# Two graph layers on one core: the last eight chunks of each group scaled on ScalarE

### What does this kernel compute?

```python
feat_all = jnp.einsum('ni,rhid->rnhd', inputs, conv_weights)
feat_src_e = feat_all[edge_type, edge_src]
feat_dst_e = feat_all[edge_type, edge_dst]
...
e = jax.nn.leaky_relu(el + er, negative_slope=LEAKY_SLOPE)
m = jax.ops.segment_max(e, edge_dst, num_segments=N_NODES)
ex = jnp.exp(e - m[edge_dst])
denom = jax.ops.segment_sum(ex, edge_dst, num_segments=N_NODES)
alpha = ex / denom[edge_dst]
h = jax.ops.segment_sum(alpha[..., None] * feat_src_e, edge_dst, num_segments=N_NODES)
```

### What was edited?

ScalarE scales chunks 24 to 31 of each group of 32, one activation for each chunk and head with that head's weight as a per-partition scale, in place, 32 in a group. In groups 1 to 30 they stand at the end of ScalarE's turn, behind the flipped block; in group 31 right behind the exponentials. VectorE does the first 24 chunks. The weights come from the four columns beside the rows, which VectorE has copied there. TensorE waits for the new semaphore `s_sa` ahead of pair 12; the counts of `s_sr` are adapted.

```diff
+BY_ACT = G - 8
...
+        def scaled_no(g, c):
+
+            return batch_no(g, c) + 1 - max(g - 1, 0)
...
                 for c in range(8, n, 8):
-                    scale_rows(g, c)
+                    if c < BY_ACT:
+                        scale_rows(g, c)
...
+            def scale_quarter(g):
+
+                ac.wait_ge(s_ef, g + 1)
+                rows_ = rows0(g)
+                for k in range(BY_ACT, G):
+                    for h in range(4):
+                        f = rows_[:, k, HD * h:HD * h + HD]
+                        ac.activation(f, f, ACT.Copy, scale=rows_[:, k, D + h:D + h + 1]).then_inc(
+                            *o.of(s_sa if (k, h) == (G - 1, 3) else None))
...
                 ac.activation(EX[0:R, :], ZR[0:R, :], ACT.Exp).then_inc(*o.of(s_xr))
+                if g == NG - 1:
+                    scale_quarter(g)
                 r = finished_in(g)
                 if r >= 0:
                     normed(r)
                     move_flipped(r)
+                if 0 < g < NG - 1:
+                    scale_quarter(g)
...
                     if q % 4 == 0:
-                        pe.wait_ge(s_oh if q else s_sr, batch_no(g, 2 * q) + 1)
-                        if q and g == NG - 1:
-                            pe.wait_ge(s_sr, batch_no(g, 2 * q) + 1)
+                        pe.wait_ge(s_oh if q else s_sr, batch_no(g, 2 * q) + 1 if q else scaled_no(g, 0))
+                        if 2 * q >= BY_ACT:
+                            pe.wait_ge(s_sa, g)
+                        elif q and g == NG - 1:
+                            pe.wait_ge(s_sr, scaled_no(g, 2 * q))
```

More of the change, by code:

```diff
@@ L373, in program @@
         s_sel = sem("s_sel")
+        s_sa = sem("s_sa")
         d_wj = sem("d_wj")
```

### Where does the old version spend its time?

How to read it: one execution, slowest core, us unless ns; L and a number is a source line. 1 busy time by engine, 2 the same in 40 slices (tenths; PEclk the granted TensorE clock), 3 DMA queues, 4 the chain that set the end, 5 groups by cost and what they waited for, 6 DMA issues and landing times.

```text
span 2721.3 us, 27607 instructions
## 1 busy us (share of the span) xinstructions
PE 1885.5 (69%) x8172; PEld 1402.3 (52%) x8172; DVE 1524.1 (56%) x3206; ACT 673.3 (25%) x1246; POOL 1994.4 (73%) x2108
## 2 busy tenths in 40 slices
PE   7993568788788788788788755655556555655555
PEld 6992455555556555455555443444444444444444
DVE  6755677777787787687778423233342333423333
ACT  3754314434433443443441200000000000000000
POOL 5866777777777777777777377777777777777775
PEclk9996778999998999899999878777887778777777
DMA  8556555665656556556563433333333333333333
GB/s 225 219 212 222 148 149 163 186 171 168 179 171 177 170 170 183 164 173 180 164 187 105 162 106 105 106 110 105 111 110 106 111 105 112 111 105 112 105 111 91
DMA packets 167121, 399.39 MB, mean 147 GB/s; under 512 B 49279, under 2 KB 75360, under 8 KB 159294
## 3 DMA queue, kind: packets, MB, share of 16 engines
q0 software_dynamic: 93920, 257.77, 34.5%
q1 hardware_dynamic: 73054, 139.85, 14.7%
HBM read 321.61 MB, written 75.86 MB: 146 GB/s over the span
## 4 chain that ended last, share of the span: by engine, by line
POOL 47%; PE 20%; issue 17%; DVE 12%; DMA 4%; ACT 1%; POOLq 0%; DVEq 0%; SPq 0%; ACTq 0%
POOL rows L899 32%; POOL Z L870 14%; PE PB L1933 7%; PE PB L1888 5%; PE PB L2070 4%; DVE Z L1411 3%; DMA Z<-tab,KI 3%; DVE ACC L1375 3%; PE PB L2028 1%; PE PB L2116 0%; DVE EV L1425 0%; PE PB L2012 0%; DVE E L1428 0%; POOL Z L824 0%; ACT H L1809 0%
## 5 line engine op out<-in xcount | busy, mean ns | idle before, releaser
L870 POOL DMA_INDIRECT Z<-tab,KI x996 | 949.6, 953 | 323.2 <-issue 281.2
L899 POOL DMA_INDIRECT rows<-tab,KI x938 | 888.0, 947 | 321.8 <-issue 285.5
L1951 PE MATMUL PB<-rows,oh 128*128 x1992 | 672.0, 511 | 502.2 <-DMA rows<-tab,KI 441.1
L1951 PEld LDWEIGHTS PB<-rows,oh 128*128 128x128 f32 x1992 | 517.1, 266 | 656.9 <-issue 551.0
L1383 DVE TENSOR_TENSOR ACC<-ACC,PB 128x256 f32 x498 | 209.5, 421 | 771.9 <-PE PB L1951 756.2
L1933 PE MATMUL PB<-Z,OHZ 128*128 128x260 f32 x1992 | 548.3, 426 | 15.0 <-DVE ACC L1375 12.6
L1933 PEld LDWEIGHTS PB<-Z,OHZ 128*128 128x128 f32 x1992 | 402.8, 212 | 105.6 <-DVE ACC L1375 25.3
L1411 DVE TENSOR_TENSOR Z<-Z,PB 128x2048 f32<-128x2048 f32 (+1 forms) x125 | 283.8, 2270 | 0.0
L1375 DVE TENSOR_TENSOR ACC<-ACC,PB 128x260 f32 x498 | 211.5, 425 | 36.8 <-PE PB L1933 20.4
L2070 PE MATMUL PB<-w,ht 128*128 128x512 f32 x448 | 218.5, 644 | 12.8 <-ACT ht L1814 12.8
L1868 ACT ACTIVATE ACC<-ACC 128x256 f32<-128x256 f32 x30 | 10.4, 406 | 767.3 <-DVE ACC L1383 767.3
(11 more groups left out here) (353 smaller groups left out, 1984.0 us busy)
## 6 DMA issues: line engine op xcount, KB each, us to landing
OHZ<-dlt SPq DMA_DIRECT2D x31, 1024.0 KB, 6.1
tab<-st SPq DMA_DIRECT2D x120, 256.0 KB, 3.6
tab<-Z SPq DMA_DIRECT2D x24, 1040.0 KB, 3.9
Z<-tab,KI POOLq DMA_INDIRECT x996
rows<-tab,KI POOLq DMA_INDIRECT x938, 2.7
TD<-typ SPq DMA_DIRECT2D x31, 256.0 KB
tab<-Z SPq DMA_DIRECT2D x5, 1024.0 KB, 7.1
xn<-xb SPq DMA_DIRECT2D x30, 128.0 KB, 3.1
```

What stands on the lines that cost most here:

```text
L870: pool.indirect_dma_start(rows0(g)[:, k, :], None, tab0, at).then_inc(d_fe[g % 2], 16)
L899: pool.indirect_dma_start(ROWS1[:, k:k + D], None, tab1, at).then_inc(d_r[c // 8 % (RING // 4)], 16)
L1951: last = pe.matmul(place1(v), OH1[:, v // 8 % 2, 2 * (v % 8) + i, :], rows_[:, D * i:D * i + D], start=(i == 0), stop=(i == 1))
```

### What were the times without the change?

| what | value |
| --- | --- |
| median of 3 runs | 2722.4 us |
| the profiled execution's own time | 2722.88 us |
| its span | 2721.3 us |
| TensorE, busy | 1885.5 us (69%) |
| VectorE (DVE), busy | 1524.1 us (56%) |
| ScalarE (ACT), busy | 673.3 us (25%) |
| GpSimd (POOL), busy | 1994.4 us (73%) |
| mean granted clock of TensorE | 0.842 |
| gathers of layer 0 | 996, from 216.2 to 1468.1 us |
| `scale_rows` on VectorE | 125 operations, 283.8 us |

### Faster or slower?

Change in run time: +1.8%.

The changed kernel takes 2770.24 us (median of 8 runs, 2768.21 to 2774.33) against 2722.85 us before (8 runs): 47.4 us more, a ratio of 1.0175 with a 95% interval of 1.0164 to 1.0186. The profiled execution of after took 2775.81 us (span 2774.2 us), 5.6 us above the median; 2.9 us of its excess over the one of before arise ahead of layer 0 (its first gather starts at 219.1 us, before at 216.2 us), where nothing was changed.

The account below looks back on a forecast made before the run. Gathers, 40.1 us per group of 32, bound the kernel before; with the scalings a 42.4 us loop sets the pace. Twenty-six groups add 60 us, the last gives back about 4: +56 us, 2778 us, range 2748 to 2810.

Parts of the forecast that it names:

- the ring: Loop of waits across TensorE, VectorE and ScalarE in 26 groups: 34.6 us without the scalings, 42.4 us with them.
- The bound by the gathers: GpSimd's 32 indirect loads at 1.25 us take 40.1 us per group; VectorE's spared 2.28 us multiply is worth nothing there.
- The price of one scaling: On ScalarE, each scaled piece of 64 columns takes 0.24 to 0.25 us, 7.8 us per group.
- The extra per group: In 26 groups the loop's 42.4 us replaces the gathers' 40.1 us: 2.3 us more each, +60 us.
- the gathers' slack: GpSimd's lead of some 5 us, used up within two groups; after that the gathers wait for pairs.
- What the last group gives back: In the last group about 4 us are regained, 2 of them the multiply VectorE is spared.
- The strongest way to the other side: Scaled pieces pipelined at 0.15 us: ScalarE's part 4.8 us, loop 39.4 us, gathers stay the bound, kernel 2720 us.

### Why was the prediction right, and what it sized wrong?

**What the change cost, and why.** The kernel became 47.4 us slower because the 32 scalings stand on ScalarE between the flipped block and the mask passes, in a ring in which each step waits for the one before it: remaining pairs on TensorE, VectorE's sums, the block's normalization and flip, ScalarE's mask passes, the first quarter moved, the own product on TensorE, its move on ScalarE, and the next remaining pairs. Without the scalings in it the ring takes some 35 us (36.5 us in one group of the kernel before, from 949.47 to 985.98 us, and 34.9 us in one with the scalings earlier in ScalarE's order), hidden under the 40.1 us of a group's 32 gathers; with 7.6 us more it takes 42 us and sets the pace. The number that shows it: with the same 32 activations a few lines earlier in ScalarE's order, where it had idled, the kernel took 2722.1 us against 2722.9 us before; in the place where the change puts them it took 2770.2 us.

**The bound by the gathers: right.** The forecast said that 32 gathers at 1.25 us set the pace and that VectorE's spared multiply is worth nothing in such a group. With nobody scaling those chunks the kernel took 2721.7 us, and VectorE waited 57.5 us longer for the gathers to land.

**The price of one scaling: right.** It was taken as 0.24 to 0.25 us, from a plain copy and a copy with two per-partition operands. The trace after has 335 ns for one and 7.64 us for 32, 0.24 us apiece; 7.8 us had been forecast. The per-partition weight is 92 ns of it: with a constant scale one takes 243 ns. The Trainium skill, page "ScalarE: Activation LUTs", section "What ACT_TABLE_LOAD costs", gives 186 ns plus 0.833 ns per element with immediates, about 93 ns for each per-partition operand, and an overlap of about 93 ns between neighbours. By the figures of that page a scaling is estimated to last 332 ns and to occupy 0.24 us, and the trace agrees with both, at 335 ns and 0.24 us.

**The ring: right as a mechanism, sized 42.4 us, measured 42.1 us.** It is there in 26 groups, those of 32 chunks whose turn also moves a finished block of targets out. The terms, as forecast and as the group from 979.91 us of the profile after has them:

| term | forecast, us | after, us |
| --- | --- | --- |
| remaining pairs to flipped block | 23.3 | 21.8 |
| 32 scalings | 7.8 | 7.6 |
| two mask passes | 7.3 | 7.4 |
| first quarter moved | 0.5 | 0.6 |
| own product | 3.0 | 4.1 |
| its move, next pairs start | 0.5 | 0.4 |
| sum | 42.4 | 41.9 |

The mean over 25 groups is 42.12 us (the move of the own product starts at 431.57 us in the first of them and at 1484.66 us in the last); before, the remaining pairs of the same groups started 40.22 us apart (425.95 to 1431.55 us). The forecast's 23.3 us is a small slip: its own start times, 949.47 and 973.09 us, lie 23.6 us apart, which would make the ring 42.7 us. Two terms missed and nearly cancelled, which is luck. The pairs ran faster, 2.43 us for the first eight matmuls against 3.67 us in the group of the kernel before on which the forecast rests. The own product ran slower, 4.1 us in each of the 26 groups; before, it took 2.2 us in 22 of 27 groups and 3.3 to 3.6 us in the other 5, one of which the forecast had started from. Both go with the place where TensorE idles: before, 5.74 us ahead of the pairs in that group; after, 5.24 us ahead of the own product. That the idle time slows what follows is not shown by a run of its own. The windows of the wait and of the own product after, and of the own product before, show the granted clock in the third column from the right:

```profile
1012.50:1017.30 4.80, 0.00 (x1) 0.01 (x1) 0.91 (x5) 4.77 (x4) 3.67 (x4) 0.75 0.42 107
1017.30:1021.40 4.10, 4.10 (x11) 2.87 (x11) 0.00 (x0) 1.40 (x3) 2.95 (x4) 0.50 0.72 220
```

```profile
982.00:985.60 3.60, 3.55 (x11) 2.56 (x10) 1.73 (x2) 0.49 (x2) 2.69 (x4) 0.59 0.92 256
```

0.50 is the lower of TensorE's two levels, 1.2 GHz.

**The extra per group: too high.** The forecast took 2.3 us more for each of 26 groups (42.4 against 40.1 us), 60 us. The times above give 1.9 us for each of 25 groups (42.12 against 40.22 us), 47.5 us, and some 3.2 us once, in the first of the 26 (43.8 instead of 40.4 us from its remaining pairs to the next; the first of the times above comes 212.9 us after the first gather instead of 209.7 us): 50.7 us in the profile, whose time lies above the median; the medians differ by 47.4 us. That the gathers' slack fills in two groups was right: their first wait for pairs that is longer than the usual 0.3 us, one of 1.57 us, ends at 477.41 us, when two of the 26 groups are through (388.23 to 474.7 us).

**What the last group gives back: the term that failed.** The forecast took 4 us off, 2 of them for VectorE's spared multiply and 2 for which it gave no reason. The stretch from the last group's remaining pairs to the first gather of layer 1 took 63.9 us before (1466.33 to 1530.19 us) and 64.2 us after (1519.83 to 1584.03 us): nothing came back. In that group VectorE's rescaling of the sums took 1.87 us instead of 0.42 us after, once, while ScalarE was scaling; that eats most of the spared 2.3 us. The overlap with ScalarE alone doesn't explain it: with the scalings in the earlier place the same operation ran beside them too, and took 0.42 us. With nobody scaling, the first gather of layer 1 came 1311.9 us after the first of layer 0, against 1314.0 us before: so the multiply is worth about 2 us there when its work vanishes (one profiled execution each). With the scalings on ScalarE in the earlier place it came after 1314.1 us, and those 2 us were not there; why is open.

So the forecast of 2778 us lies 8 us above the measured median of 2770.24 us: it took 9.3 us too much for the pace, and a refund that didn't come took 4 us off again, which leaves 5 us too much. The other 3 us lie between the profiled executions and the medians, and no trace places them. The strongest way to the other side, a scaling pipelined at 0.15 us, had the threshold right but isn't this kernel: with a constant as the scale one scaling takes 0.15 us from start to start (32 in 4.67 us), and the kernel took 2723.7 us.

### What carries over to other kernels?

An engine busy for 25% of the span may still have no room in the place where work is put: follow the ring of waits through that place, add its pieces, and compare the sum with the pace of the stage. Moving work off an engine that waits for landings buys only more waiting; moving it into another engine's ring cost nothing here up to a threshold and about its full length beyond it. With 32 scalings at a constant scale, 4.67 us per group, nothing was lost; with the weights as scales, 7.64 us per group, 47 us; with 16 more of them, 3.95 us more per group, another 108 us. If it must move, look in the receiving engine's order for a gap where it waits anyway: here the same 32 activations behind the exponentials cost nothing, and a few activations later 47 us.

### What did the runs show of the hardware?

- A short ScalarE activation of 128x64 is mostly fixed cost: it took 243 ns with a constant scale and 335 ns with a per-partition one. The part that grows with the 64 elements is 52 ns of it by an estimate from two copies of this trace: 128x256 in 0.39 us and 128x512 in 0.60 us, 0.82 ns per element.
- An idle stretch of TensorE went together with slower matmuls behind it. In the kernel after, the own product of each of the 26 groups with the ring followed an idle stretch of 4.9 to 6.6 us and took 4.1 us, at a granted clock of 0.50 in the group shown; in the group behind those 26, right behind other matmuls, the same ten matmuls took 2.2 us. In the kernel before they always stood right behind other matmuls and took 2.2 us in 22 of 27 groups, but 3.3 to 3.6 us in 5 (granted clock 0.59 in one of them). So an idle stretch directly ahead isn't needed for a slow one, and no run isolated its part.
- Once in 31 times, VectorE's 128x256 rescaling took 1.87 us instead of 0.42 us. It wasn't isolated, and its cause is open.
